# Attention loop of a decoder layer on one core: the sums of squares of q and k move ahead of the low parts of the next q and k on VectorE

## The edit

In each of the 29 steps that run `dve_step`, the sum of squares stands directly behind the maxima, and `dve_qk` behind it. No instruction is added or taken away, and the other engines' programs are the same.

```diff
         self.dve_max(dve, g, n)
+        if ahead2:
+            self.dve_squares(dve, (g + 2) % KVH, n + 2)
         if not (last and g == KVH - 1):
             self.dve_qk(dve, (g + 1) % KVH, n + 1)
         if ahead2:
-            self.dve_squares(dve, (g + 2) % KVH, n + 2)
             self.dve_v(dve, (g + 2) % KVH, n + 2)
         self.dve_rec(dve, n)
```

## The computation

```python
q = rms_norm((x @ wq).reshape(B, L, 16, 128), q_norm_w)
k = rms_norm((x @ wk).reshape(B, L, 4, 128), k_norm_w)
k_ctx = rms_norm((ctx @ wk_ctx).reshape(B, T, 4, 128), k_norm_w)
q = q * cos + rotate_half(q) * sin
k = k * cos + rotate_half(k) * sin
...
scores = einsum('blhd,bmhd->bhlm', q, k_full) / sqrt(128) + mask
probs = softmax(scores)
out = einsum('bhlm,bmhd->blhd', probs, v_full).reshape(B, L, 2048) @ wo
```

## Baseline

| | before |
|---|---|
| median of 3 runs | 796.71 us (792.43 to 797.33) |
| profiled execution, its time | 796.34 us |
| profiled execution, its span | 794.6 us |
| mean granted TensorE clock | 0.979 |
| TensorE matmul busy | 726.5 us (91%) |
| VectorE busy | 574.1 us (72%) |
| ScalarE busy | 457.3 us (58%) |
| GpSimd busy | 353.9 us (45%) |

### Its profile

How to read it: one execution, slowest core, us unless ns; L and a number is a source line. 1 busy time by engine, 2 the same in 40 slices (tenths; PEclk the granted TensorE clock), 3 DMA queues, 4 the chain that set the end, 5 groups by cost and what they waited for, 6 DMA issues and landing times. The chain is left out here.

```text
span 794.6 us, 15240 instructions
## 1 busy us (share of the span) xinstructions
PE 726.5 (91%) x5040; PEld 651.7 (82%) x5040; DVE 574.1 (72%) x1173; ACT 457.3 (58%) x1002; POOL 353.9 (45%) x512
## 2 busy tenths in 40 slices
PE   4998999875999999999999998799899999999995
PEld 3887666665888888888888887788799999999984
DVE  4864777864778787878787888367567778777466
ACT  4452333354777677777777776244367777777421
POOL 0002566475998777777777775007200000000072
PEclk9999999997999999999999999879999999999998
DMA  9003300015110000000000000117546766673032
GB/s 289 1 1 121 126 1 0 23 51 185 35 34 1 7 0 7 0 7 0 7 0 0 0 0 1 63 41 272 173 143 226 248 213 201 233 237 127 27 93 67
DMA packets 45939, 64.82 MB, mean 82 GB/s; under 512 B 4288, under 2 KB 34880, under 8 KB 45632
## 3 DMA queue, kind: packets, MB, share of 16 engines
q1 hardware_dynamic: 39936, 56.39, 21.4%
q0 software_dynamic: 1536, 4.20, 1.6%
q10 hardware_dynamic: 4416, 3.58, 1.5%
HBM read 53.14 MB, written 11.01 MB: 81 GB/s over the span
## 5 line engine op out<-in xcount | busy, mean ns | idle before, releaser
L1775 POOL DMA_INDIRECT gu_raw<-rows_out,slot x16 | 15.6, 973 | 199.3 <-DMA rows_out<-y_sb 194.7
L413 ACT ACTIVATE under_dt<-two,nb,under_raw 128x256 f32<-128x256 f32 x128 | 70.9, 560 | 37.5 <-DVE nb L496 37.1
L1910 ACT ACTIVATE sg<-bg 128x256 f32<-128x256 f32 (+1 forms) x95 | 40.8, 430 | 88.0 <-PE bg L68 85.8
L66 PE MATMUL bg<-xb_hi,gu_hi 128*128 128x256 f32 x300 | 86.2, 287 | 1.9 <-DVE xb_lo L2023 1.9
L594 POOL TENSOR_SCALAR under_dt<-under_dt,rec 128x256 f32<-128x256 f32 x128 | 83.8, 673 | 6.3 <-DVE rec L542 6.3
L2000 DVE TENSOR_TENSOR hf<-sg,bg 128x256 f32<-128x256 f32 (+1 forms) x95 | 45.0, 475 | 55.5 <-ACT sg L1910 54.0
L68 PE MATMUL bg<-xb_hi,gu_lo 128*128 128x256 f32 x300 | 84.9, 283 | 0.0
L67 PE MATMUL bg<-xb_lo,gu_hi 128*128 128x256 f32 x300 | 84.8, 283 | 0.0
L66 PE MATMUL two<-under_h 128*128 128x256 f32 (+1 forms) x208 | 67.9, 326 | 0.7 <-ACT under_dt L413 0.7
L66 PE MATMUL bd<-dn_hi,eh_hi 128*128 128x256 f32 x220 | 62.3, 283 | 0.3 <-DVE eh_lo L2006 0.3
L68 PE MATMUL bd<-dn_hi,eh_lo 128*128 128x256 f32 x220 | 62.3, 283 | 0.0
(11 more groups left out here) (289 smaller groups left out, 2554.1 us busy)
## 6 DMA issues: line engine op xcount, KB each, us to landing
gu_raw<-in_gu SPq DMA_DIRECT2D x17, 1280.0 KB, 6.0
dn_raw<-in_dn SPq DMA_DIRECT2D x17, 640.0 KB, 7.5
rows_in<-under_dt SPq DMA_DIRECT2D x1, 3840.0 KB, 14.4
rows_out<-y_sb SPq DMA_DIRECT2D x30, 128.0 KB, 2.1
x_blk<-rows_in ACTq DMA_DIRECT2D x13, 256.0 KB, 2.6
under_raw<-in_wq SPq DMA_DIRECT2D x1, 2048.0 KB, 7.7
under_raw<-in_wkv SPq DMA_DIRECT2D x1, 2048.0 KB, 12.4
under_raw<-in_wo SPq DMA_DIRECT2D x4, 512.0 KB, 3.9
```

The source lines that it names most:

```text
L66: pe.matmul(out, lh, rh, start=first, stop=False)
L413: act.activation(self.prob[:, g % 2, h, :], self.b_s[:, h // 2, (h % 2) * MW:(h % 2 + 1) * MW], ACT.Exp, bias=self.nb[:, h:h + 1], scale=s ...
L1910: act.activation(sg[:, u % 3, 0:width(u)], gate_of(u), ACT.Silu).then_inc(f_sg, 1)
```

## On the chip

| | before | after |
|---|---|---|
| median of 11 runs | 795.14 us (791.23 to 797.33) | 800.88 us (799.57 to 806.36) |
| profiled execution, its span | 794.6 us | 800.5 us |
| start of the last normalised tokens, which ends the attention | 508.4 us | 518.2 us |
| mean granted TensorE clock of the profiled execution | 0.979 | 0.987 |

What follows compares the result with a forecast made beforehand. The prediction took a ring of engines with two nearly equal paths to bound the attention loop: 24.7 us of new wait less 18.9 us regained is 6 us, up to 8.4; it took 8 us, 805 us, 8 in 10 between 797 and 812.

Steps and rivals of the forecast that it cites:

- the ring of two paths: Attention loop: two nearly equally long paths run from the low parts of q to the copies of the projections.
- the shorter path through GpSimd's roots: Low parts of q, sum of squares, GpSimd's inverse roots, scaling of k, copies; the change starts the sum 1.05 us earlier.
- the longer one through the projection: Low parts of q straight to TensorE's projection, then the copies; lengthened by 0.94 us, with about 0.1 us of slack.
- The new wait: TensorE ahead of the projection: a gap of some 0.85 us in each of 29 steps, 24.7 us.
- The old wait that ends: TensorE's wait ahead of the transposes, 18.9 us over the loop, about 0.65 us a step, to be regained.
- The sum: Attention loop's net: 24.7 us less 18.9 us is 6 us more, up to 8.4 us without slack; 8 us taken.
- its three chances: Whole kernel: 0.07 for faster by over 1%, 0.45 for within 1%, 0.48 for slower by over 1%.
- The way out that the forecast named: At the projection: with 0.5 us of slack, 12.8 us of new wait against 18.9 us regained, 791 us.

## Afterwards

### Why the prediction was right in its direction, and where its terms were off

The main cause is shown: in the changed order the sum of squares (0.95 us) runs ahead of the low part of q, and TensorE, which must not overwrite the bank of q before, waits for it. The matmuls' idle time ahead of the projection grew from 3.9 to 25.5 us between 195 and 485 us. With the sum placed one instruction later, behind the low part of q and ahead of that of k, that idle time stayed at 4.1 us and the kernel took 782.74 us against 796.36 us before, where the changed kernel had taken 800.88 us against 795.14 us.

The steps of the loop add up. On the mean of 22 of them, the low part of q ended 0.60 us behind the scaled maxima before and 1.57 us in the changed kernel, 0.97 us more. ScalarE's copies started 0.69 us behind the projection's end before, held by the roots, and 0.12 us in the changed kernel, 0.57 us less. The maxima took 0.09 us less. A step took 10.12 us before and 10.41 us after; 29 x 0.29 = 8.4 us of the 9.8 us by which the attention ends later.

Point by point:

- **The direction and the ring of two paths.** The forecast said that the shorter path through GpSimd's roots would give way to the longer one through the projection. It did: ScalarE's wait for the roots fell from 45.7 to 15.8 us (200 to 480 us), and its copies, which had not waited for the projection, waited 30.9 us for it.
- **The new wait.** The forecast put 0.85 us on each of 29 steps, 24.7 us. The rows show 25.5 - 3.9 = 21.6 us. With an unused sum ahead of the low part of q, and the sum for the roots in its old place and cut to one column, so that the roots came no earlier, the wait was there too (21.1 us) and the kernel took 798.34 us against 796.36 us; with the changed order and a sum of one column it was gone (4.1 us ahead of the projection), at 779.80 us.
- **The old wait that ends.** This term was mis-sized, and its reason was wrong. The forecast let 18.9 us ahead of the transposes come back. That is the idle time of the weight loads, which overlap the matmuls; 7.5 us of it stayed, as issue time. The matmuls themselves had stood idle there for 8.5 us, and that is what came back, all of it. Nor did the early roots bring it back: with the unused sum, and the roots no earlier, the copies also started 0.12 us behind the projection's end, and the matmuls did not wait ahead of the transposes. Once the projection is late, the roots are in time by themselves.
- **The sum.** The forecast added up 24.7 - 18.9 to 6 us and took 8 us. On the matmuls it is 21.6 - 8.5 = 13.1 us, of which smaller waits give back some: their whole idle time in the stretch grew by 10.6 us, and the attention ended 9.8 us later. With 8.5 us in place of 18.9 us the forecast's own sum would have been 16 us, so that it came near is in part luck: both terms were too large. It was somewhat low for the loop and yet high for the kernel, whose median rose by 5.7 us, 0.8%. A rise of over 1%, to which the forecast gave the highest of its three chances, did not come.
- **What the forecast did not have.** In the two profiled executions the router behind the attention ran at the lower TensorE clock before (granted 0.50, products of 6.83 us) and at the full one after (3.64 us), which gave back 3.8 us. Other executions fit: in 13 runs of the kernel before on one chip, those with a mean clock of 0.985 to 0.987 took 791.3 to 793.0 us, those with 0.978 to 0.981 took 796.4 to 798.7 us. Of the 13 executions of the changed kernel, 12 had at least 0.983. Against the first group the loss is about 800.9 - 792 = 9 us, that of the loop; the one with 0.979 took 806.36 us, some 9 us above the second group. Why the changed kernel met the full clock more often was not tested.
- **The way out that the forecast named**, half a microsecond of slack at the low part of q, was not there: in one step of the kernel before, the projection began 0.14 us behind its end, and of the 0.97 us by which the low part came later, 21.6 / 28 = 0.77 us for each of 28 projections became idle time.

A second effect was found and ruled out as the cause of the difference. VectorE's products that scale the maxima stretch when GpSimd adds the rotated q beside them. Holding that sum back made the kernel before take 785.18 us and the changed one 789.51 us, both against 796.86 us: a gain for either order, and the attention of the two ended 10.0 us apart, as without the hold. The overlap also has a part in the gap between the changed kernel and the one with the unused sum, whose attention ends at 518.2 and 510.6 us. Of these 7.6 us, 1.8 us lie ahead of the attention's first maxima (176.2 and 174.4 us). A step takes 10.41 and 10.25 us, 29 x 0.16 = 4.6 us; 0.07 us of the 0.16 us are in the maxima and their products, 0.09 us between them and the end of the low part of q. The rest stays open.

### What to carry to other kernels

When an engine's instruction is moved forward, the instructions that it overtakes pay its whole length, so look at which of them frees a buffer for the bottleneck engine: here the best of the places tried was right behind that one instruction, and the two neighbouring slots were worth 782.7 and 800.9 us. In a ring of nearly equal paths a shortened path gives back only what the next path allows, and nothing where the same change makes the next path the longer one. Size the gain by the idle time of the matmuls (8.5 us here) and not by that of the weight loads, which overlap them (18.9 us). Compare the stage that was changed as well as the total, since a clock level in a later stage can hide several microseconds.

### What the runs showed of the hardware

A VectorE product on 128x2 elements with two inputs from SBUF took 0.16 us where GpSimd had nothing running. Beside a GpSimd sum of 1.29 us it took 0.92 us in one step of the changed kernel, and up to 1.12 us over the loop. In the traces of the kernel before and of the changed kernel, 41 such products began while that sum ran, and every one ended about 0.02 us after it. With that sum moved away, the group's mean fell from 452 ns (kernel before) to 260 ns. The Trainium skill, page SBUF — State Buffer, section "SBUF: two separate sides", says that VectorE instructions with two SBUF inputs and GpSimd instructions that read SBUF take turns on a shared port pair, which the first holds for its whole length. The traces agree: the short product waited out the end of the long sum (0.02 us behind it, 41 times of 41) instead of sharing with it.
